# Preparation of weights and first batch merged into the attention block of a two-layer kernel

### Which function is being tuned?

```python
x = x + _layernorm(attn(_layernorm(x)))        # x: (16, 512, 128) f32, 16 batches
x = x + _layernorm(moe(_layernorm(x)))         # 8 experts, the best 2 per token
# attn:
mixed = einsum('btd,cd->btc', x, W_qkv)        # 384 channels: q, k, v
mixed = silu(causal_conv(mixed, conv_w, 4 taps))
q, k, v = split(mixed);  z = x @ W_z.T
beta = sigmoid(x @ W_b.T);  g = -exp(A_log) * softplus(x @ W_a.T + dt_bias)
for t in range(T):                             # 16 heads of 8
    S = S * exp(g_t) + outer(k_t, v_t * beta_t)
    o_t = q_t @ S
out = (o * rsqrt(mean(o * o) + 1e-6) * silu(z)) @ W_out.T
```

### What does the change do?

The preparation block and the barrier behind it are gone. What it did stands ahead of the pipeline's loop in the attention block, together with step -2 (normalisation and values of batch 0), and the loop begins at -1.

- x comes in parts of 1, 4, 5 and 6 batches instead of four of 4. SyncE loads the value rows of W_qkv, the taps and x part 0 first, the rest by need; ScalarE issues four small loads itself. The weights are waited for in four groups (`v_in`, `k_in`, `a_in`, `g_in`), not as 13 loads.
- Weights are laid out by channel group: one bank holds the four taps of values, keys or queries, and each group is transposed and split by itself.
- Statistics: part 0 first; parts 1 and 2 ahead of the loop, behind the weights; part 3 (24 tiles) in step 0 of VectorE between `low(2)` and `gate(0)`. The deviations are taken in three shares, of part 0, of parts 1 and 2, of part 3.
- The load of the experts' w2, the eight padding writes and the bias rows move to step 2 of SyncE; the bias is centred on 8 partitions instead of 1, in step 1 of VectorE, and passes through DRAM.

```diff
+    X_PARTS = ((0, 1), (1, 5), (5, 10), (10, 16))
...
-                with nc.Block() as blk:          # the preparation block, removed
...
+                    # PE, ahead of the loop
+                    pe.wait_ge(s["const_ident"], 1)
+                    weight_transposes(2, B_C0)
+                    u_transposes(0)
+                    weight_transposes(1, B_C1)
+                    weight_transposes(0, B_K)
+                    pe.wait_ge(s["a_in"], 16 * 6)
...
+                    pe.wait_ge(s["const_pool"], 1)
+                    pe.wait_ge(s["setup_act"], 1)
+                    pe.wait_ge(s["setup_lo"], 1)
+                    conv_v(0)
+                    pe.wait_ge(s["setup_act"], 7)
+                    pe.wait_ge(s["setup_lo"], 4)
+                    pe.wait_ge(s["setup_dve"], 4)
...
+                    # DVE, ahead of the loop
+                    part_moments(dve, 0)
+                    dve.wait_ge(s["v_in"], 32)
+                    dve.wait_ge(s["k_in"], 32)
+                    for g in (1, 0):
+                        for j in range(K):
+                            last = dve.tensor_scalar(wt[:, g, j, :], wq[:, g, :], cw[:, g, j:j + 1], None, ALU.mult)
+                        last.then_inc(s["setup_wt"], 1)
+                    share_shifts(dve, 0)
...
+                    weight_low(2, B_C0, 1)
+                    low(0)
+                    weight_low(1, B_C1, 2)
+                    weight_low(0, B_K, 3)
...
+                    part_moments(dve, 1)
+                    part_moments(dve, 2)
...
-                    for k in range(FIRST, LAST + 1):
+                    for k in range(FIRST + 1, LAST + 1):
...
+                        if k == -1:
+                            share_shifts(dve, 1)
+                        if valid(nn):
+                            low(nn)
+                        if k == 0:
+                            dve.wait_ge(s["const_pool"], 1)
+                            part_moments(dve, 3)
+                        if k == 1:
+                            share_shifts(dve, 2)
+                            centre_bias()
...
+                    # ACT, ahead of the loop
+                    act.wait_ge(s["v_in"], 32)
+                    for j in range(K):
+                        last = act.activation(wt[:, 2, j, :], wq[:, 2, :], ACT.Copy, scale=cw[:, 2, j:j + 1])
+                    last.then_inc(s["setup_wtv"], 1)
+                    act.wait_ge(s["const_eps"], 1)
+                    share_deviations(act, 0)
+                    units(0)
+                    weight_high(2, B_C0, 1)
+                    high(0)
+                    weight_high(1, B_C1, 2)
+                    weight_high(0, B_K, 3)
...
+                    act.preload_act_table_set(SILU_SET)
+                    values_of(0)
...
+                        if k in (-1, 1):
+                            share_deviations(act, 1 if k < 0 else 2)
...
+                    # SP
+                    sp.dma_start(wq[:, 2, :], W_qkv[2 * P:3 * P, :]).then_inc(s["v_in"], 16)
+                    sp.dma_start(cw[:], conv_w.rearrange("(g p) o k -> p g (o k)", p=P)).then_inc(s["v_in"], 16)
+                    load_x(0)
+                    for g in (1, 0):
+                        sp.dma_start(wq[:, g, :], W_qkv[g * P:(g + 1) * P, :]).then_inc(s["k_in"], 16)
...
+                        if k == 2:
+                            sp.dma_start(w2[:], mlp2_w.rearrange("e (c p) d -> p e c d", p=P)).then_inc(w2_in, 16)
+                            sp.wait_ge(s["setup_b2"], 5)
+                            sp.dma_start(bias_rows.rearrange("h e f -> e h f"), b2hl[:]).then_inc(s["bias_out"], 16)
...
+                            sp.wait_ge(s["bias_out"], 16)
+                            sp.dma_start(b2p[0:2], bias_rows).then_inc(s["bias_row"], 16)
```

More of the change, by code:

```diff
@@ L47, in build_program @@
     QUARTERS = 4
+    X_PARTS = ((0, 1), (1, 5), (5, 10), (10, 16))
     GLU_MAX = LIMIT / (1.0 + math.exp(-ALPHA * LIMIT))
     Q_EPS = 4.0 * HD * EPS_MS
-    assert D == P and T == 512 and HD == 8 and K == 4 and 2 * HID == 512 and NB % QUARTERS == 0
+    assert D == P and T == 512 and HD == 8 and K == 4 and 2 * HID == 512 and NB == X_PARTS[-1][1]
     rows = nc.dram_tensor("routed_rows", [E * REGION + SPARE * Q, W], F32, kind="Internal").ap()
     results = nc.dram_tensor("expert_results", [TOP * N, P], F32, kind="Internal").ap()
-    values = nc.dram_tensor("values", [2, P, T], F32, kind="Internal").ap()
+    bias_rows = nc.dram_tensor("bias_rows", [2, E, P], F16, kind="Internal").ap()
     xv = x.rearrange("b (p c) d -> p b (c d)", p=P)
@@ L132, in build_program, with part_moments @@
+            wz, wo = at("wz", [P, P]), at("wo", [P, P])
+            wab = at("wab", [H, 2, P])
+            hb0 = at("hb0", [H, 2])
+            gw0 = at("gw0", [P, E])
+            b2, b2s = at("b2", [E, P]), at("b2s", [E, 1])
+            b2hl = at("b2hl", [E, 2, P], F16)
+            wsum = at("wsum", [P, 1])
             g_st, g_mv, g_neg, g_ln, g_rs, g_nb = (sem(n) for n in ("g_st", "g_mv", "g_neg", "g_ln", "g_rs", "g_nb"))
-            def group_moments(dve, g):
+            def part_moments(dve, g):
+                lo, hi = (C * b for b in X_PARTS[g])
@@ L135, in group_moments @@
                 dve.wait_ge(x_in[g], 16)
-                after(dve, g_mv, g)
-                for i in range(GC):
-                    last = dve.bn_stats(st1[:, i, :], X[:, g * GC + i, :])
+                for i in range(lo, hi):
+                    last = dve.bn_stats(st1[:, i, :], X[:, i, :])
                 last.then_inc(g_st, 1)
                 dve.wait_ge(g_st, g + 1)
-                for i in range(GC):
-                    last = dve.bn_aggr(MV1[:, g * GC + i, :], st1[:, i, :])
+                for i in range(lo, hi):
+                    last = dve.bn_aggr(MV1[:, i, :], st1[:, i, :])
@@ L151, in group_deviations, with share_deviations @@
+            SHARES = ((0, 1), (1, 3), (3, 4))
+            def share_deviations(act, n):
+                first, end = SHARES[n]
+                cut = slice(C * X_PARTS[first][0], C * X_PARTS[end - 1][1])
+                act.wait_ge(g_mv, end)
                 act.activation(RS1[:, cut], MV1[:, cut, 1], ACT.Ln, bias=EPS_LN_AT).then_inc(g_ln, 1)
-                act.wait_ge(g_ln, g + 1)
+                act.wait_ge(g_ln, n + 1)
                 act.activation(RS1[:, cut], RS1[:, cut], ACT.Exp, scale=-0.5).then_inc(g_rs, 1)
[L155 to L158, removed]
-                dve.tensor_tensor(NB1[:, cut], NEGM[:, cut], RS1[:, cut], ALU.mult).then_inc(g_nb, 1)
@@ new lines, in share_shifts @@
+            def share_shifts(dve, n):
+                first, end = SHARES[n]
+                cut = slice(C * X_PARTS[first][0], C * X_PARTS[end - 1][1])
+                dve.wait_ge(g_neg, end)
+                dve.wait_ge(g_rs, n + 1)
+                dve.tensor_tensor(NB1[:, cut], NEGM[:, cut], RS1[:, cut], ALU.mult).then_inc(g_nb, 1)
+            s = sems("v_in k_in a_in g_in const_ident const_pool const_eps setup_pe setup_act setup_wt setup_wtv setup_lo "
+                     "setup_dve setup_b2 bias_out bias_row wstage")
@@ L503, in positions, with weight_transposes @@
                         last.then_inc(s_pos, 1)
-                    for k in range(FIRST, LAST + 1):
-                        b1, b2, e = k + 1, k + 2, k - 1
-                        if valid(b1):
-                            conv_k(b1)
-                            conv_q(b1)
+                    def weight_transposes(g, to):
+                        if g == 2:
+                            pe.wait_ge(s["setup_wtv"], 1)
+                        else:
+                            pe.wait_ge(s["setup_wt"], 2 - g)
+                        for j in range(K):
+                            last = pe.transpose(to[:, j * P:(j + 1) * P], wt[:, g, j, :], ident[:])
+                        last.then_inc(s["setup_pe"], 1)
+                    pe.wait_ge(s["const_ident"], 1)
[4 more added lines that the diff above has]
+                    pe.wait_ge(s["a_in"], 16 * 6)
+                    for a in range(2):
+                        pe.matmul(B_D[:, a * P:(a + 1) * P], wab[:, a, :], rep[:].rearrange("h a b -> h (a b)"),
+                                  start=True, stop=True)
+                    pe.transpose(B_D[:, 2 * P:3 * P], wz[:], ident[:]).then_inc(s["setup_pe"], 1)
+                    pe.transpose(B_N[:, 0:P], wo[:], ident[:])
+                    pe.matmul(B_N[:, P:P + 2], rep[:].rearrange("h a b -> h (a b)"), hb0[:],
+                              start=True, stop=True).then_inc(s["setup_pe"], 1)
+                    pe.wait_ge(s["const_pool"], 1)
[6 more added lines that the diff above has]
+                    for k in range(FIRST + 1, LAST + 1):
+                        nx, nn, e = k + 1, k + 2, k - 1
+                        if valid(nx):
+                            conv_k(nx)
+                            conv_q(nx)
                         if valid(k):
@@ L512, in _ @@
```

(223 more changed lines are left out.)

244 lines of the change are left out of this document (28 added, 216 removed).

### What did one profiled run look like?

One profiled execution on the slowest core, in us unless ns is written; L12 is line 12 of the kernel. 1 busy time (PEld: TensorE's weight loads), 2 busy tenths in 40 slices (PEclk: granted clock), 3 DMA queues, 4 the chain that ended last, 5 costly groups with the idle time before them and its releaser, 6 DMA issues. The chain is left out here.

```text
span 780.6 us, 13133 instructions
## 1 busy us (share of the span) xinstructions
PE 638.4 (82%) x3436; PEld 402.2 (52%) x3436; DVE 548.8 (70%) x1164; ACT 530.3 (68%) x1413; POOL 449.2 (58%) x473
## 2 busy tenths in 40 slices
PE   2358999999999999999998730079999999998497
PEld 2123455445545455454554320068888988887243
DVE  5529779888889888898888750257777877776045
ACT  3154899988898988989886330047777877776066
POOL 4003344597786867868678577116667766677200
PEclk9988999999999999999999755579999999999699
DMA  7604554345643456444564211223333333321493
GB/s 256 195 11 98 108 122 107 72 107 135 150 107 85 121 136 141 104 96 120 136 150 110 52 59 55 65 62 88 90 104 91 91 90 93 92 88 54 160 366 121
DMA packets 60360, 87.55 MB, mean 112 GB/s; under 512 B 9913, under 2 KB 30044, under 8 KB 60290
## 3 DMA queue, kind: packets, MB, share of 16 engines
q1 hardware_dynamic: 51586, 69.79, 34.3%
q0 software_dynamic: 8704, 16.93, 7.5%
HBM read 25.69 MB, written 24.28 MB: 64 GB/s over the span
## 5 line engine op out<-in xcount | busy, mean ns | idle before, releaser
L887 POOL TENSOR_TENSOR Sv<-Sv,qs 128x512 f32<-128x512 f32 x128 | 158.5, 1270 | 97.9 <-DVE Sv L552 94.6
L1193 POOL DMA_INDIRECT expert_results<-yw,G x144 | 143.0, 993 | 93.6 <-issue 46.9
L895 POOL DMA_INDIRECT routed_rows<-tr,slot x128 | 125.2, 978 | 59.5 <-issue 35.6
L552 DVE TENSOR_TENSOR_SCAN Sv<-bank,kv 128x512 f32<-128x512 f32 x128 | 146.0, 1201 | 1.4
L458 PE MATMUL bank<-Sv,red 128*128 128x512 f32 x256 | 132.0, 621 | 9.7 <-POOL Sv L887 9.0
L1041 PE MATMUL bank<-w,hid 128*128 x576 | 87.6, 288 | 0.0
L1151 ACT ACTIVATE thi<-bank,ns 128x256 f16<-128x256 f32 x72 | 34.1, 474 | 69.4 <-PE bank L1005 66.0
L401 PE MATMUL bank<-xhi,wchi 128*128 128x512 f16 x192 | 75.6, 394 | 6.6 <-ACT vs L700 3.8
L1015 PE MATMUL bank<-thi,w1hi 128*128 128x256 f16 x288 | 79.2, 275 | 0.0
L1016 PE MATMUL bank<-thi,w1lo 128*128 128x256 f16 x288 | 79.1, 275 | 0.0
L1017 PE MATMUL bank<-tlo,w1hi 128*128 128x256 f16 x288 | 79.1, 275 | 0.0
(11 more groups left out here) (209 smaller groups left out, 1298.8 us busy)
## 6 DMA issues: line engine op xcount, KB each, us to landing
kv<-vw SPq DMA_DIRECT2D x128, 256.0 KB, 4.5
G<-routed_rows SPq DMA_DIRECT2D x72, 130.0 KB, 2.2
Y<-expert_results SPq DMA_DIRECT2D x16, 512.0 KB, 10.2
X<-in_L_attn_x_dram SPq DMA_DIRECT2D x4, 1024.0 KB, 6.9
tr<-tr SPq DMA_DIRECT2D x16, 256.0 KB, 2.7
out_dram<-X SPq DMA_DIRECT2D x16, 256.0 KB, 2.0
expert_results<-yw,G POOLq DMA_INDIRECT x144, 2.3
routed_rows<-pad SPq DMA_DIRECT2D x16, 130.0 KB, 3.4
```

What stands on the lines that cost most here:

```text
L552: dve.tensor_tensor_scan(Sv[:, v], B_D[:], kv[:, v], 0.0, ALU.mult, ALU.add).then_inc(s_scan, 1)
L887: pool.tensor_tensor(Sv[:, v], Sv[:, v], qs[:, b % 2], ALU.mult).then_inc(s_qS, 1)
L895: pool.indirect_dma_start(rows, bass.IndirectOffsetOnAxis(ap=slot[:, g % 2, h * C + c, k:k + 1], axis=0), tr[:, r, c, k, :], None).then_in ...
L1193: pool.indirect_dma_start(results, bass.IndirectOffsetOnAxis(ap=G[:, t % DEPTH, h, P + 1:W].bitcast(I32), axis=0), yw[:, t % RING, h], Non ...
```

### How fast was the old version?

| what | value |
|---|---|
| device time, median of 3 (lowest to highest) | 785.17 us (784.68 to 785.31) |
| profiled execution | 782.3 us, span 780.6 us |
| PE, DVE, ACT, POOL busy in the span | 82%, 70%, 68%, 58% |
| 0:30 us: PE, DVE, ACT, POOL busy | 5.07, 14.10, 6.64, 9.61 us |
| 30:60 us: PE, DVE, ACT, POOL busy | 18.38, 12.61, 13.47, 0.00 us |

### What happened to the run time?

Run time went down by 2.7%.

The changed kernel takes 764.36 us (median of 4 runs, 763.46 to 765.99) against 785.24 us before (784.68 to 787.32) in the same runs: ratio 0.9729, 95% interval 0.9709 to 0.975, so 20.9 us less. The profiled execution took 765.18 us, its span 763.4 us; the span of the one before was 780.6 us.

A forecast was written before the change was run, and what follows sets the result against it. The prediction took the attention from about 60 us on to be bound by TensorE, so an earlier start shortens the kernel equally. It summed 785.2 - 29 + 5 = 761 us, with 756 to 768 us as the range.

The forecast's parts named there:

- The start of batch 0: Start of the attention: normalisation of batch 0 was to begin from about 8.2 us, instead of 29.36.
- The first value convolution: TensorE's value convolution of batch 0 was to start at about 12.5 us instead of 33.59, 21 us sooner.
- The first values: First deviations no longer stand behind a group's statistics ahead of the first values: about 5 us more gained.
- A start 29 us sooner: Sum for the start: 21 us for the value convolution, about 5 for the values, about 3 for the statistics.
- the statistics that no longer stand ahead of VectorE's first product of kv: Step -1: without sixteen tiles of statistics ahead of the first product, about 3 us more gained.
- Given back, 5 us: Part 3 ahead of gate(0) takes 6.7 us against 1.65 us of VectorE idle time; about 5 us lost.
- Steps 1 and 2: Centred bias and shifts cost VectorE 1 to 2 us, mostly idle time; w2 and padding load half-busy DMA engines.
- The rival: SyncE's writes and waits in step 2, with part 3, hold scans back over 29 us: about 788 us; slower 0.02.

### Why was the prediction right, and where its terms were off?

Predicted were 761 us with 756 to 768 as the range; measured were 764.36 us, 20.9 less than before. Below, a lead is how much sooner an operation starts in the changed kernel than in the kernel before, and the gate of a batch is VectorE's product zr with the z branch, which TensorE waits for.

**The main cause.** The kernel is faster because TensorE starts its first value convolution 18.5 us sooner and ends its first query convolution about 25 us sooner. The attention runs at the pace of TensorE (busy 24.34 of 25 us from 85 to 110 us in the kernel before), and what brings its first work forward is passed on to the end. The gates of batches 1 to 15 all start 19.2 to 19.4 us sooner. The start gains from four sources, each seen in a run of its own. Moving only the tail of the preparation block (w2, padding, bias) into the attention took the kernel before from 784.3 to 775.9 us. Putting the deviations of parts 1 and 2 back ahead of the first values took the changed kernel from 764.4 to 772.9 us. With a first part of four batches again it took 770.2 us, and with all weights late and waited for as one 768.1 us. In the traces, at the gate of batch 3, these are 8.7, 9.7, 4.4 and 2.9 us; part 3 ahead of the first gate takes 6.8 back, read from the run that moved it. The sum, 25.7 - 6.8 = 18.9, is near the 19.3 of the change itself, but the sources overlap and need not add up, so part of that agreement is chance. Normalisation of batch 0 gained 21.0 us, of which the tail made 10.0, the small first part 5.8 and the weights by need 3.1. The remaining 2.1 stay open; neither the removed barrier nor the new layout of the weights was tried alone.

**The start of batch 0: right.** The prediction had normalisation of batch 0 at about 8.2 us; it began at 8.35, for 29.36 before.

**The first value convolution: 2.6 us too early in the prediction.** It took over the 4.2 us that lay between normalisation and this convolution before and came to 12.5 us; measured were 15.08. The distance before held no weight work. Now TensorE does eight transposes and the small projections (10.96 to 15.15 us) behind the transposes of batch 0, though the input was complete at 12.52.

**The first values: right in kind, sized too low.** Taking them out from behind the statistics was priced at 5 us. The lead grew from 18.5 us at the convolution to 25.0 at the values, 6.5 us. Part of what TensorE gained here is clock: before, it waited 3.81 us for these values, and eight multiplications of the query convolution behind started 0.43 us apart. Without the wait they start 0.22 apart, and the lead of TensorE grew from 23.2 us at the first multiplication of that convolution to 24.9 at the last.

**A start 29 us sooner: the step that failed.** The sum added 21 us for the convolution, 5 for the values and 3 for the statistics that no longer stand ahead of VectorE's first product of kv, and took the lead of that product for the lead of the pipeline. The product did start 28.6 us sooner, but as 18.5 + 6.5 + 3.6: that it meets 29 is luck, as the misses cancel. And TensorE does not hang on it alone. Normalisation of batch 1 now waits for the shifts of the later parts, behind the weighting of batch 0, and had a lead of 23.8 us. The products of kv behind the first waited 1.56 us for DMAs. At the end of the step, when VectorE splits the input of batch 2, the lead was 26.0 us (56.49 for 82.50), 3 less than the sum had.

**Given back, 5 us: mis-sized.** The statistics of the last six batches (part 3, 24 tiles) stood ahead of the first gate, and the wait for them was priced well: they took 6.6 us, TensorE waited 5.09 us, and the lead fell from 26.0 to 21.2. What the sum lacked is the clock. Behind the wait TensorE ran at a granted clock of 0.50, with eight multiplications of 512 columns 0.43 us apart instead of 0.22, 8 x 0.21 = 1.7 us. At VectorE's split in the next step 1.4 of these were left (lead 19.8), and centring the bias ahead of the second gate took 0.5 (lead 19.3). That is 26.0 - 19.3 = 6.7 in place of 5. With the same tiles taken in idle time of VectorE the kernel took 757.0 us, 7.4 less, at a clock of 1.00 behind the gate. The two levels are 1.2 and 2.4 GHz; the Trainium skill (TensorE: Matmul & The Clock Gate, What's actually happening) says that the slower one is the default and activity releases it. By that rule a wait can cost more than its length, and the trace agrees: the clock fell in the wait and rose again at about 70.5 us, after TensorE had been at work without a gap since 65.14. The Trainium skill (TensorE: Matmul & The Clock Gate, Wait — 56ns, not 53.3ns?) gives 426.7 and 215.7 ns from start to start for 512 columns at the two levels, and the trace agrees with 0.43 and 0.22 us.

Together the two misses take 3.0 and 1.7 us from the forecast gain of 24. By the lead in the trace it is 19.3 us, by the medians 20.9; the rest is within what executions of the same kernel differ by.

**Steps 1 and 2: right but for half a microsecond.** The bias and the shifts in step 1 were put at 1 to 2 us of VectorE, mostly in idle time, and at nothing in the sum; they took 2.4 us (86.93 to 89.30), of which 0.5 held up the second gate. The forecast had w2, the padding and the bias rows free of cost in step 2: the lead does not move between the gates of batches 1 and 3. The rival, that SyncE's waits there would hold back the scans and bring 788 us, did not occur.

### What carries over to other kernels?

Where a pipeline is bound by one engine, price a change of its start at that engine: follow its own first operations, in order, and not the engine that shows the largest lead. In this kernel work put ahead of an operation the bound engine waits for cost its length less the idle time there (6.6 - 1.65, for a wait of 5.09 us), plus what the engine lost on the slower clock behind the wait (1.7 us). The same work was free in pieces in front of an operation whose input comes later anyway: 24 tiles of statistics in three pieces were worth 6 to 7 us over the same tiles in one.

### What did the runs show of the hardware?

- A wait of TensorE of 5.09 us was followed by multiplications of 512 columns at half rate up to about 70.5 us (those from 67.17 on), one of 6.43 us by such for 3.8 us (28.92 to 32.74). The clock added 1.7 us to the first, and 1.9 us (9 x 0.21) to the second. Behind a wait of 3.81 us in the kernel before, the first three multiplications started at most 0.26 us apart and only the next eight 0.43 us: here the clock fell after the work had resumed.
- Four tiles of 128 x 128 took 0.87 us of statistics and 0.38 of aggregation, 16 tiles 3.18 and 1.17, 24 tiles 4.72 and 1.69. Taken as three pieces of 8 tiles, at 1.64, 0.64 and 0.17 us for the negated means each, the 24 tiles took about 7.4 us of VectorE instead of 6.6.
- 256 KB of x, issued third at 1.71 us, were there for VectorE at 4.53 us; 1 MB in its place at 7.88 us.
